# A graph layer with a routed feed-forward net on one core: x loads four pairs ahead in one row of loads, first expert weights requested earlier, one buffer cleared later

## The chip, the cores and the metric

The kernel runs on one core of a Trainium2 chip, as one launch. The metric is device time in microseconds (us). A profile is of one execution; the times are of separate runs.

The engines named below: TensorE (PE), VectorE (DVE), ScalarE (ACT), GpSimd (POOL) and SyncE (SP). SP only issues DMAs here. "PEq", "DVEq", "SPq" are the sequencers of these engines.

## The reference

The inputs are `x` (6250 nodes x 256) and 200,000 edges `src -> dst`, sorted by `dst`.

```python
xn = _layernorm(x, axis=-1)
x = x + _L0_gnn_ref(xn, src, dst, ...) + _L0_mix_ref(xn[None], ...)[0]
x = x + _L0_ffn_ref(_layernorm(x, axis=-1)[None], ...)[0]
```

- `_L0_gnn_ref`: attention over the graph, 8 heads of 32. `q` of the target node times `k` of each source node, a softmax over the edges that enter a node, the weighted sum of `v`, then a matrix `Wa`.
- `_L0_mix_ref`: `k` and `v` are the head-wise normalised rows; one 32x32 matrix per head is summed over all nodes and then applied to every row.
- `_L0_ffn_ref`: each node goes to the 2 best of 8 experts (`W1` 256x1024, gelu, `W2` 1024x256).

## The kernel before

The nodes are padded to 50 tiles of 128 rows. The work has three stages.

**Projection** (from about 30 to 335 us of the span) walks the tiles in 25 pairs. For pair i VectorE sums heads and centres the normalised rows (`hsum`, `xc`), takes the statistics of the x rows of pair i + 1 (line 1330, two instructions), finishes the head-wise variances, scales into `nh`, adds the bias to q and to k and v (`evict`, lines 1352 and 1354), and between the two evictions normalises pair i + 1 (line 1342). The rows of q, x and xn stand side by side in `stg`, a ring of `RING` = 26 tiles. `AT_RING` = 13 is the pair from which on slots of the ring are used a second time.

SP has one ordered queue. Its body for pair i is `store_pair(i)` (two stores of k and v to the table in DRAM, each after its eviction), a load of x for pair i + 2, and `stored(i)`, which waits until both stores have landed and then raises `st_free`. VectorE's eviction of k and v of pair i + 1 waits for `st_free`, since `kvst` is one buffer. From pair 11 on (`AT_RING - 2`) the load also waits on `ring_out[m]`, raised when eight scattered tiles have left the ring: tiles 0 to 7 for m = 0, 8 to 15 for m = 1, 16 to 23 for m = 2. The wait sits between `store_pair` and `stored`.

GpSimd first gathers 50 rows of edge blocks (line 408, `rows`), then 26 windows of source indices. After pair 5 VectorE waits for the 50 gathers (`rows_in`) and computes the order of the nodes (lines 1406 to 1489), which takes until 140 us. After pair 9 (`AT_MASK` = 10) VectorE fills the windows (lines 1394 and 1396) and raises `mask_ready`. GpSimd waits for that, clears `kv[0]` (line 696) and then scatters one tile after another to their sorted places (line 413), about 1.3 us each; after tiles 11, 19 and 27 it gathers eight more windows into the freed slots.

**Start of the passes** (335 to 400 us). SP loads indices, then q rows and one tile of x rows, writes a zero zone to the routed rows in DRAM (line 533), waits until that has landed (`zone_out`), and then issues the loads of the first rows (`load_first`: `rxs`, `rtag` and the first weights `rw1`) and of `rw2` and `rb2` (`load_second`). ScalarE clears `kv[1]`, `kv[2]`, `kv[3]` (line 1140) and half of `acc`, copies the first q and computes four masks (line 1136, `msk_ready`). VectorE waits for `msk_ready` and `kv_ready` and starts the first pass. TensorE needs `rw2` and `rb2` before its first products (`second(0)`), and only then raises `half_summed`, without which VectorE cannot weigh (line 1599).

**Passes** (to about 3080 us). A pass treats four groups, k = 0 to 3, in the buffers `kv[0]` to `kv[3]`. GpSimd gathers eight times 128 rows for a group (line 408); VectorE multiplies with q (1574), reduces (1578), weighs (1599); TensorE sums (908) and beside it runs one tile of experts. The first step of pass i + 1 on GpSimd waits for `rows_ready`, which VectorE raises in `place_rows`, group k = 2 (line 1738). `kv[3]` is weighed once, with weights of zero, before it is first gathered. After the passes the rest of the expert tiles are worked off.

Of the kernel before, what the change touches and what calls it, by code (L numbers as in the profile page):

```python
# [79 lines left out]
RUNS = (NT - RING) // RUN  # L80

PJ = 7
ATT = 8 * UNROLL
SPL = 10
REL = 23
# [2 lines left out]
def bcast(ap, dims):  # L88
    return ap.to_broadcast(dims)


def build(nc, a, out):
# [6 lines left out]
    with ExitStack() as root:  # L99
# [7 lines left out]
        def sem(name):  # L107
# [259 lines left out]
        names = """firsts_in kind_used fold_done kind_ready kind_ps q_ready place_ready  # L367
            tab_in mask_ready q_out pool_const w_in small_in dve_pre dve_prj dve_pjl dve_attl dve_spt dve_spl dve_re step
            act_pre pe_pre block_ready rows_in start_ready window_in sched_ready sched_out 
               xnt_ready kvst_ready st_free kv_out x_in0 x_in1 x_free var_ready std_ready  # L370
            xn_ready xt_ps hss_ready xc_ready sq_ready hstd_ready nh_ready proj_ps gram_ps mix_ready sum_diag sum_row xn_kept ffn_in b1_ps ffn_const
            kv_ready kv0_ready o_const msk_ready va_ready vb_ready half_summed summed tile_q o_idx o_winin o_kvidx o_gath o_sready o_pready
            o_vready o_sum o_qfree o_qin over_done over_ready zone_out blank_out first_ready
# [54 lines left out]
        def _(sp):  # L428
# [3 lines left out]
            def load_x(i, first):  # L432
                for b in range(2):
                    sp.dma_start(stg[:, bass.ds(2 * i + b - first, 1), D:2 * D].rearrange("p a f -> p (a f)"),
                                 a["x"][bass.ds((2 * i + b) * P, P), :]).then_inc(S[f"x_in{b}"], 16)

            load_x(0, 0)
            sp.wait_ge(S["pool_const"], 5)
            for n, r in enumerate(("rel_att", "rel_msg")):
# [17 lines left out]
            def move_pairs(lo, hi):  # L457
                with sp.Fori(lo, hi) as i:
                    store_pair(i)
                    sp.wait_ge(S["x_free"], i + 2)  # L460
                    load_x(i + 2, 0)
                    stored(i)

            sp.sem_inc(S["st_free"], 1)
            sp.wait_ge(S["x_free"], 1)
            load_x(1, 0)
            move_pairs(0, AT_START)
            sp.wait_ge(S["sched_ready"], 1)
            sp.dma_start(schedd.rearrange("(c p) w -> p c w", p=P), sch_i[:, :, :]).then_inc(S["sched_out"], 16)
# [1 line left out]
            sp.wait_ge(S["sched_out"], 16)  # L471
            sp.dma_start(sched[:, :], schedd.rearrange("(a f) w -> a (f w)", a=1)).then_inc(S["sched_out"], 16)
            sp.dma_start(rho_i[:, :], schedd[SCHED:SCHED + NPASS, 0].partition_broadcast(P)).then_inc(S["sched_out"], 16)
            move_pairs(AT_START + 1, AT_RING - 2)
            for i in range(AT_RING - 2, NT // 2):
                store_pair(i)
                if i + 2 < NT // 2:
                    sp.wait_ge(ring_out[(2 * i + 4 - RING) // RUN], 16 * RUN)
                    sp.wait_ge(S["x_free"], i + 2)
                    load_x(i + 2, RING)  # L480
                stored(i)

            def load_idx(k, entry):
# [29 lines left out]
            def load_second(e):  # L513
                sp.dma_start(rw2[:, :, :], a["L0_ffn_W2"][bass.ds(e, 1)].rearrange("e (c p) n -> p (e c) n", p=P))\
                    .then_inc(S["r_w2_in"], 16)
                sp.dma_start(rb2[:, :], a["L0_ffn_b2"][bass.ds(e, 1), :]).then_inc(S["r_w2_in"], 16)

            def load_first(row, e):
                sp.dma_start(rxs[:, :, :], xsd[bass.ds(row, TOK), 0:D].rearrange("(b p) f -> p b f", p=P))\
                    .then_inc(S["r_xs_in"], 16)  # L520
                sp.dma_start(rtag[:, :, :], xsd[bass.ds(row, TOK), D:XW].rearrange("(b p) f -> p b f", p=P))\
                    .then_inc(S["r_tag_in"], 16)
                sp.dma_start(rw1[:, :, :], a["L0_ffn_W1"][bass.ds(e, 1)].rearrange("e (c p) n -> p (e c) n", p=P))\
                    .then_inc(S["r_w1_in"], 16)

# [3 lines left out]
            for b in range(2):  # L529
                load_q(b, b + 2)  # L530
            load_tile(1)
            sp.wait_ge(S["mix_ready"], 1)
            sp.dma_start(xsd[ZONE:ZONE + TOK, :].rearrange("(b p) f -> p b f", p=P),
                         bcast(zrows[:, :].unsqueeze(1), [P, 2, XW])).then_inc(S["zone_out"], 16)
            sp.wait_ge(S["zone_out"], 16)
            sp.wait_ge(S["sel_ready"], 1)
            sp.wait_ge(S["first_ready"], 1)
            load_first(ZONE, 0)
            load_second(0)

            def second_weights(j):
                sp.wait_ge(S["r_y_ps"], j + 1)
# [5 lines left out]
            def next_expert(j):  # L548
                sp.wait_ge(S["sel_ready"], j + 2)
                sp.sem_inc(S["step"], 1)  # L550
                e = expert()
                row = sp.value_load(sel_i[0:1, 0:1], min_val=0, max_val=ZONE)
                sp.wait_ge(S["r_h_ps"], 4 * j + 4)
                sp.wait_ge(S["r_half"], j + 2)
                sp.wait_ge(S["scattered"], 32 * j + 64)
                load_first(row, e)

            def next_tile(j):
                sp.wait_ge(S["res_ps"], j + 1)
# [505 lines left out]
        def _(act):  # L1065
# [70 lines left out]
                return ac(msk[k], idx[k][:, :], ACT.Relu, scale=MASK, bias=half_skip)  # L1136

            act.dma_start(tab3[:, :, :], sqd[:, META:ROW].rearrange("(t p) w -> p t w", p=P)).then_inc(S["tab_in"], 16)
            for k in range(1, UNROLL):
                ac(kv[k][:, :, 0:2 * D], bcast(zero_col.unsqueeze(2), [P, SLOTS, 2 * D]), ACT.Copy)\  # L1140
                    .then_inc(S["vb_ready"] if k < UNROLL - 1 else S["kv_ready"], 1)
            ac(acc[:, NT // 2:, :], bcast(zero_col.unsqueeze(2), [P, NT // 2, SW]), ACT.Copy).then_inc(S["kv_ready"], 1)
            flag = act.value_load(counts[0:1, 1:2], min_val=0, max_val=1)
            with act.If(flag > 0):
# [10 lines left out]
            for k in range(UNROLL):  # L1155
                act.wait_ge(idx_in[k], 16)
                ins = empty_slots(k)
            ins.then_inc(S["msk_ready"], 1)

            def head(j):  # L1160
                act.wait_ge(S["x3_ps"], j + 1)
# [106 lines left out]
        def _(dve):  # L1268
# [67 lines left out]
            def normal_rows(i, first, pl):  # L1336
                for b in pairs:
                    dve.wait_ge(S["std_ready"], 2 * i + b + 1)
                    pl(v.reciprocal(rstd[:, b, :], rstd[:, b, :]))
                    dve.wait_ge(S["var_ready"], 2 * i + b + 1)  # L1340
                    dve.wait_ge(S["xn_kept"], 2 * i + b + 1)
                    ts(xn[:, b, :], row(i, b, 1, first), mv[:, b, 0:1], rstd[:, b, :], ALU.subtract, ALU.mult)\
                        .then_inc(S["xn_ready"], 1)
                dve.wait_ge(S["xn_ready"], 2 * i + 2)
                dve.sem_inc(S["x_free"], 1)

            def pair(i, first, first_next):
                pl = chain(dve, S["dve_pjl"], i, PJ)
# [266 lines left out]
            def tile_of(place):  # L1615
                return place // GROUPS
# [11 lines left out]
            flag = dve.value_load(counts[0:1, 1:2], min_val=0, max_val=1)  # L1628
            with dve.If(flag > 0):
                dve.wait_ge(S["o_const"], SLOTS)  # L1630
                dve.wait_ge(S["kv_ready"], 2)
                dve.sem_inc(S["dve_pre"], 1)
                dve.wait_ge(S["pe_pre"], 7)
                lo = chain(dve, S["dve_spt"])
# [130 lines left out]

            passes = dve.value_load(counts[0:1, 0:1], min_val=1, max_val=PASSES)
            dve.wait_ge(S["msk_ready"], 1)
            dve.wait_ge(S["kv_ready"], 2)
            for k in range(UNROLL):
                v.memset(shrink[k], 1.0)  # L1770
                link(v.memset(weight[k], 0.0))
            with dve.Fori(0, passes) as i:
                n = [0]
                re = chain(dve, S["dve_re"], i, REL)

                def step(ins):
                    ins.then_inc(S["dve_attl"], 1)
                    n[0] += 1
                    return n[0]

                def after(m):
                    dve.wait_ge(S["dve_attl"], i * ATT + m)

                place = {}
                for k in range(UNROLL):
                    k1, k2 = (k - 1) % UNROLL, (k - 2) % UNROLL
                    dve.wait_ge(gathered[k], 16 * SLOTS * i + 16 * SLOTS)
                    dve.wait_ge(S["tile_q"], UNROLL * i + k + 1)
                    a_prod = step(times_q(k, q_ps[:, 0:D].unsqueeze(1)))

                    if k == 0:
                        r = tile_at(i + 1)
                    if k == 1:
                        r_before = tile_at(i)
                    for part in early.get(k, ()):
                        part(i, re, r, r_before if k else None)
                    after(a_prod)
                    a_red = step(scores(k))
                    for j in ([-2, 0, -1] if k == 0 else [k]):
                        place[j] = group(UNROLL * i + 2 + j)  # L1800
                    t, t2 = tile_of(place[k]), tile_of(place[k - 2])
                    dve.wait_ge(p_ready[k1], i + 1)
                    dve.wait_ge(S["half_summed"], UNROLL * i + k + 1)
                    weigh(k1, 0).then_inc(S["va_ready"], 1)
                    after(a_red)
                    a_mask = step(mask(k, msk[k]))
                    dve.wait_ge(S["summed"], UNROLL * i + k + 1)
                    weigh(k1, 1).then_inc(S["vb_ready"], 1)
                    after(a_mask)
                    a_max = step(minus_max(k))  # L1810
                    a_acc = step(acc_scale(k2, t2))
                    after(a_max)
                    a_min = step(running(k, t))
                    after(a_acc)
                    step(acc_add(k2, t2))
                    after(a_min)
                    a_shift = step(below_max(k))
                    after(a_shift)
                    rescale(k, t).then_inc(s_ready[k], 1)
                    for part in late.get(k, ()):  # L1820
                        part(i, re, r, r_before if k else None)
                assert n[0] == ATT, n[0]
                assert re.n[0] == REL, re.n[0]
# [112 lines left out]
```

## Time and profile before

| | us |
|---|---|
| median of 3 runs | 3313.47 |
| lowest and highest | 3312.63 to 3314.89 |
| the profiled execution | 3309.98 |
| its span | 3308.3 |

| engine | busy us | share of the span |
|---|---|---|
| PE | 2607.1 | 79% |
| DVE | 2554.7 | 77% |
| POOL | 2240.6 | 68% |
| ACT | 1216.6 | 37% |

A view of waits gives, for an instruction and what released it, the sum of the waits, their number and the longest. A timeline gives start and duration of each instruction and, in brackets, the idle time before it and what ended it. The chain of waits is followed back from the last instruction of the kernel.

### The profile page before, as it was taken

What the parts mean: (1) busy time and instruction counts of PE and PEld (TensorE: products, weight loads), DVE (VectorE), ACT (ScalarE), POOL (GpSimd) and SP (SyncE); (2) the same over time, 40 slices, a digit from 0 to 9 for tenths busy, and PEclk for the clock granted to TensorE, in tenths of its full rate; (3) what the DMA queues carried; (4) which work ended last, traced back from release to release, by engine and by line L of the source; (5) the groups of instructions that cost most, each with busy time, mean ns of one, the idle gap of its engine ahead of it and who ended that gap; (6) DMA issues with size and microseconds to landing.
All of it is one profiled execution on the core that took longest, in us unless ns stands there. A gap on an engine that the chain in (4) does not pass through costs nothing.

```text
span 3308.3 us, 54643 instructions
## 1 busy us (share of the span) xinstructions
PE 2607.1 (79%) x10885; PEld 2048.3 (62%) x10886; DVE 2554.7 (77%) x6101; ACT 1216.6 (37%) x2811; POOL 2240.6 (68%) x2181
## 2 busy tenths in 40 slices
PE   6478588888877878878787888788888878878698
PEld 4244466666666666666566666666666666656587
DVE  5778688888878888888888888888888888885221
ACT  2123443344433433433443343343334334334322
POOL 6362577777777777777777777777777777772122
PEclk9789799999989998999998988898899989899899
DMA  4366677777777787777778777777777777765463
GB/s 113 68 244 218 200 239 243 239 242 237 227 247 226 220 251 227 231 235 239 219 216 246 232 214 246 214 242 229 230 232 223 235 231 228 235 204 141 131 165 59
DMA packets 409787, 704.63 MB, mean 213 GB/s; under 512 B 117910, under 2 KB 266514, under 8 KB 409626
## 3 DMA queue, kind: packets, MB, share of 16 engines
q0 software_dynamic: 170752, 464.76, 47.7%
q1 hardware_dynamic: 210538, 212.50, 20.3%
q10 hardware_dynamic: 28464, 27.03, 2.7%
q14 instruction: 24, 0.20, 0.0%
q8 instruction: 9, 0.15, 0.0%
HBM read 683.67 MB, written 75.09 MB: 229 GB/s over the span
## 4 chain that ended last, share of the span: by engine, by line
POOL 30%; issue 29%; DVE 14%; DMA 12%; PE 9%; DVEq 3%; SPq 1%; POOLq 1%; ACT 0%; ACTq 0%
POOL kv L408 26%; DMA kv<-kv_table,idx 6%; POOL out L417 3%; PE ps_h L1050 2%; PE ps_y L1059 2%; DMA stg<-x 2%; DVEq L1613 2%; POOL routed_rows L413 2%; DVE prod L1574 1%; PE ps_out L951 1%; DMA routed_rows<-xrow,rowi 1%; DVE wv L1599 1%; PE ps_sum L908 1%; DVE kvst L1354 1%; DMA idx<-sorted_rows 1%
## 5 line engine op out<-in xcount | busy, mean ns | idle before, releaser
L408 POOL DMA_INDIRECT kv<-kv_table,idx x1760 | 1767.6, 1004 | 539.9 <-issue 519.8
L908 PE MATMUL ps_sum<-wv,ident 128*128 128x264 f32 x3536 | 961.3, 432 | 373.0 <-DVE wv L1599 373.0
L908 PEld LDWEIGHTS ps_sum<-wv,ident 128*128 128x128 f32 x3536 | 739.6, 214 | 573.7 <-DVE wv L1599 432.8
L1574 DVE TENSOR_TENSOR prod<-kv,q_ps 128x2048 f32<-128x2048 f32 x220 | 502.5, 2284 | 283.2 <-DMA kv<-kv_table,idx 269.0
L1599 DVE TENSOR_TENSOR wv<-kv,soft_ps 128x1056 f32<-128x1056 f32 x442 | 550.6, 1246 | 4.3 <-PEq L1010 4.3
L1578 DVE TENSOR_REDUCE ex<-prod 128x64 f32<-128x2048 f32 x220 | 501.9, 2282 | 14.9 <-DVE rmine L1715 12.8
L951 PE MATMUL ps_out<-rw,rhid 128*128 128x256 f32 x1904 | 513.1, 430 | 0.0
L951 PEld LDWEIGHTS ps_out<-rw,rhid 128*128 128x128 f32 x1904 | 401.9, 217 | 110.2 <-issue 46.8
L944 PE MATMUL ps_hid<-rxst,rw 128*128 128x256 f32 x1888 | 426.9, 379 | 0.0
L944 PEld LDWEIGHTS ps_hid<-rxst,rw 128*128 128x128 f32 x1888 | 354.1, 190 | 45.7
L1123 ACT COPY m_tab<-nmax 128x8 f32 x220 | 43.9, 199 | 658.0 <-DVE corr L1593 650.8
L1173 ACT ACT_TABLE_LOAD x114 | 146.3, 1283 | 350.5 <-PE ps_hid L944 333.4
L417 POOL DMA_INDIRECT out<-ryst,rtok x96 | 155.1, 1615 | 117.4 <-DVE ryst L1708 71.5
L1124 ACT ACT_TABLE_LOAD x165 | 211.7, 1283 | 0.8
L1173 ACT ACTIVATE rhid<-ps_hid,b 128x256 f32<-128x256 f32 x472 | 186.0, 475 | 15.3 <-PE ps_hid L944 13.9
L413 POOL DMA_INDIRECT routed_rows<-xrow,rowi x120 | 122.1, 1018 | 66.1 <-issue 40.6
L1164 ACT ACTIVATE rxst<-ps_hid 128x512 f32<-128x512 f32 x59 | 35.3, 598 | 352.9 <-PE ps_hid L969 352.9
L417 POOL DMA_INDIRECT out<-yst,slot_tok x22 | 34.3, 1561 | 161.9 <-DVE yst L1912 73.0
L958 PE MATMUL ps_turn<-ident,x 128*128 128x128 f32 x118 | 29.4, 336 | 129.3 <-ACT x L1201 129.2
L949 PE MATMUL ps_out<-rb,ones 1*128 1x256 f32 x238 | 93.7, 477 | 21.4 <-DMA rb<-L_ffn_b 14.3
L1132 ACT COPY q_ps<-qst 128x256 f32<-128x256 f32 x221 | 86.0, 389 | 64.9 <-DVE prod L1574 64.8
L958 PEld LDWEIGHTS ps_turn<-ident,x 128*128 128x128 f32 x118 | 13.6, 156 | 151.8 <-ACT x L1201 151.3
(375 smaller groups left out, 3312.0 us busy)
## 6 DMA issues: line engine op xcount, KB each, us to landing
rw<-L_ffn_W SPq DMA_DIRECT2D x120, 1024.0 KB, 7.9
qst<-sorted_rows SPq DMA_DIRECT2D x222, 128.0 KB
kv<-kv_table,idx POOLq DMA_INDIRECT x1760
w_all<-L_ffn_W ACTq DMA_DIRECT2D x16, 1024.0 KB, 8.1
fx<-sorted_rows SPq DMA_DIRECT2D x60, 256.0 KB
rxs<-routed_rows SPq DMA_DIRECT2D x60, 256.0 KB, 3.6
kv_table<-kvst SPq DMA_DIRECT2D x50, 256.0 KB
stg<-x SPq DMA_DIRECT2D x50, 128.0 KB, 2.7
```

Of the source, the lines that this page charges most:

```text
L408: pool.indirect_dma_start(out=dst_ap, out_offset=None, in_=table, in_offset=bass.IndirectOffsetOnAxis(ap=idx_ap, axis=0), bounds_check=bou ...
L413: pool.indirect_dma_start(out=table, out_offset=bass.IndirectOffsetOnAxis(ap=idx_ap, axis=0), in_=src_ap, in_offset=None, bounds_check=bou ...
L417: pool.indirect_dma_start(out=table, out_offset=bass.IndirectOffsetOnAxis(ap=idx_ap, axis=0), in_=src_ap, in_offset=None, bounds_check=bou ...
L908: ins = mm(ps_sum[k % 2][:, 0:SW], ident[:, :], wv[:, s * SW:(s + 1) * SW], start=(s == 0), stop=(s == SLOTS - 1))
L944: ins = mm(ps_hid[q % 2][:, h, :], rw1[:, c, c0:c0 + P], rxst[:, c, :], start=(c == 0), stop=(c == HALVES - 1), skip_group_check=True)
L949: mm(ps_out[:, b * D:(b + 1) * D], ones[0:1, :], rb2[:, :], start=True, stop=False)
L951: ins = mm(ps_out[:, b * D:(b + 1) * D], rhid[:, c, b * P:(b + 1) * P], rw2[:, c, :], start=False, stop=(c == HC - 1))
L1124: ac(weight[k], ex[k][:, :], ACT.Exp)
L1173: ins = ac(rhid[:, c, :], ps_hid[q % 2][:, h, :], ACT.Gelu, bias=b1[:, bass.ds(e * HC + c, 1)])
L1574: return tt(prod[:, :].rearrange("p (s f) -> p s f", s=SLOTS), kv[k][:, :, 0:D], bcast(q, [P, SLOTS, D]), ALU.mult)
L1578: return red(ex[k][:, :], prod[:, :].rearrange("p (a d) -> p a d", d=DK), X, ALU.add)
L1599: return tt(wv[:, :].rearrange("p (s d h) -> p s d h", s=SLOTS, h=H)[:, sl], kv[k][:, sl, D:KVW].rearrange("p s (d h) -> p s d h", h=H), b ...
```

## The change

Three edits.

1. Loads of x run four pairs ahead (`LEAD` = 4) and are held in order by a wait for the load before (`next_x`); the semaphore `x_free` is gone. The wait on `ring_out` moves with them, from pair 11 to pair 9.
2. The loads of the first `rw1`, `rw2` and `rb2` are issued right after `mix_ready`, ahead of the write of the zero zone; the rows `rxs` and `rtag` stay behind it.
3. `kv[3]` is cleared after the masks and `msk_ready`; VectorE waits for that clear in the passes, at k = 0, ahead of the weighing, and no longer ahead of the passes.

```diff
+LEAD = 4
...
+            def next_x(i, first):
+                for b in range(2):
+                    sp.wait_ge(S[f"x_in{b}"], 16 * i)
+                load_x(i, first)
...
                 with sp.Fori(lo, hi) as i:
                     store_pair(i)
-                    sp.wait_ge(S["x_free"], i + 2)
-                    load_x(i + 2, 0)
+                    next_x(i + LEAD, 0)
                     stored(i)

             sp.sem_inc(S["st_free"], 1)
-            sp.wait_ge(S["x_free"], 1)
-            load_x(1, 0)
+            for i in range(1, LEAD):
+                next_x(i, 0)
             move_pairs(0, AT_START)
...
-            move_pairs(AT_START + 1, AT_RING - 2)
-            for i in range(AT_RING - 2, NT // 2):
+            move_pairs(AT_START + 1, AT_RING - LEAD)
+            for i in range(AT_RING - LEAD, NT // 2):
                 store_pair(i)
-                if i + 2 < NT // 2:
-                    sp.wait_ge(ring_out[(2 * i + 4 - RING) // RUN], 16 * RUN)
-                    sp.wait_ge(S["x_free"], i + 2)
-                    load_x(i + 2, RING)
+                if i + LEAD < NT // 2:
+                    sp.wait_ge(ring_out[(2 * (i + LEAD) - RING) // RUN], 16 * RUN)
+                    next_x(i + LEAD, RING)
                 stored(i)
...
             sp.wait_ge(S["mix_ready"], 1)
+            load_first_weights(0)
+            load_second(0)
             sp.dma_start(xsd[ZONE:ZONE + TOK, :].rearrange("(b p) f -> p b f", p=P),
                          bcast(zrows[:, :].unsqueeze(1), [P, 2, XW])).then_inc(S["zone_out"], 16)
             sp.wait_ge(S["zone_out"], 16)
             sp.wait_ge(S["sel_ready"], 1)
             sp.wait_ge(S["first_ready"], 1)
-            load_first(ZONE, 0)
-            load_second(0)
+            load_rows_of(ZONE)
...
-            for k in range(1, UNROLL):
-                ac(kv[k][:, :, 0:2 * D], bcast(zero_col.unsqueeze(2), [P, SLOTS, 2 * D]), ACT.Copy)\
-                    .then_inc(S["vb_ready"] if k < UNROLL - 1 else S["kv_ready"], 1)
+            def clear(k):
+                return ac(kv[k][:, :, 0:2 * D], bcast(zero_col.unsqueeze(2), [P, SLOTS, 2 * D]), ACT.Copy)
+
+            for k in range(1, UNROLL - 1):
+                clear(k).then_inc(S["vb_ready"], 1)
...
             ins.then_inc(S["msk_ready"], 1)
+            clear(UNROLL - 1).then_inc(S["kv_ready"], 1)
...
                 dve.wait_ge(S["xn_ready"], 2 * i + 2)
-                dve.sem_inc(S["x_free"], 1)
...
             dve.wait_ge(S["msk_ready"], 1)
-            dve.wait_ge(S["kv_ready"], 2)
...
                     t, t2 = tile_of(place[k]), tile_of(place[k - 2])
+                    if k == 0:
+                        dve.wait_ge(S["kv_ready"], 2)
                     dve.wait_ge(p_ready[k1], i + 1)
```

`load_first` is split into `load_rows_of` (`rxs`, `rtag`) and `load_first_weights` (`rw1`); within the passes both are called one after the other, as before.

## Rows read from the trace of the kernel before

**Rows 1.** The page's chain that ended last, shares of the span by engine.

```profile
POOL 30%; issue 29%; DVE 14%; DMA 12%; PE 9%; DVEq 3%; SPq 1%; POOLq 1%; ACT 0%; ACTq 0%
```

**Rows 2.** Waits, 0 to 450 us: engine, line, releaser: us in total, times, longest.

```profile
DVE st L1330 <- DMA stg<-x: 41.8, 24, 3.8
```

**Rows 3.** Timeline of DVE, pairs 6 and 7: start us, us, instruction, idle before.

```profile
140.38 0.74 DVE L1358 TENSOR_REDUCE hsum<-xn 128x8 f32<-128x256 f32 x2 [0.50 <-DVE rowi L1489]
...
145.23 0.68 DVE L1354 TENSOR_TENSOR kvst<-ps_kv,bias 128x512 f32<-128x512 f32 x1
...
148.16 0.73 DVE L1358 TENSOR_REDUCE hsum<-xn 128x8 f32<-128x256 f32 x2
...
151.94 0.43 DVE L1330 BATCH_NORM_STATS2 st<-stg 128x6 f32 x1 [2.04 <-DMA stg<-x]
...
155.14 0.68 DVE L1354 TENSOR_TENSOR kvst<-ps_kv,bias 128x512 f32<-128x512 f32 x1
```

**Rows 4.** Waits of DVE, first from 30 to 97 us, then from 138 to 177.

```profile
DVE st L1330 <- DMA stg<-x: 13.3, 6, 3.1
...
DVE st L1330 <- DMA stg<-x: 5.7, 3, 2.0
```

**Rows 5.** Timeline of POOL, the last of the 50 gathers of edge blocks.

```profile
84.88 1.08 POOL L408 DMA_INDIRECT rows<-dst,block_i  x1 [0.30 <-issue]
```

**Rows 6.** Timeline of DVE, the first instruction that reads those blocks.

```profile
97.04 6.82 DVE L1406 TENSOR_TENSOR rows<-rows,node_f 128x6400 int32<-128x6400 int32 x1
```

**Rows 7.** Timeline of POOL: scatters of tiles 7 and 15 out of the ring.

```profile
194.68 0.98 POOL L413 DMA_INDIRECT sorted_rows<-stg,place_i  x1 [0.30 <-issue]
...
215.88 0.98 POOL L413 DMA_INDIRECT sorted_rows<-stg,place_i  x1 [0.30 <-issue]
```

**Rows 8.** The view of the tensor `sorted_rows`, 0 to 340 us: its scatters' landing.

```profile
DMA to landing us min/median/max: 3.1/4.1/5.6
```

**Rows 9.** Timeline of DVE: first k and v eviction of pair 10, start of pair 11.

```profile
189.04 0.68 DVE L1354 TENSOR_TENSOR kvst<-ps_kv,bias 128x512 f32<-128x512 f32 x1
...
192.11 0.74 DVE L1358 TENSOR_REDUCE hsum<-xn 128x8 f32<-128x256 f32 x2
```

**Rows 10.** Timeline of SP: the two loads of x issued after pair 10.

```profile
193.25 1.63 SPq L434 DMA_DIRECT2D stg<-x  x2
```

**Rows 11.** Waits of SP's queue, 192 to 216 us.

```profile
SPq L455 <- DMA kv_table<-kvst: 2.8, 2, 2.1
```

**Rows 12.** Timeline of SP at the start of the passes.

```profile
348.58 0.43 SPq L533 DMA_DIRECT2D routed_rows<-zrows  x1
353.85 0.39 SPq L519 DMA_DIRECT2D rxs<-routed_rows  x1
...
355.83 1.55 SPq L516 DMA_DIRECT2D rb<-L_ffn_b  x1
```

**Rows 13.** The chain of waits in order of time, 328 to 425 us: start us, us, what.

```profile
355.83 13.25 DMA rb<-L_ffn_b
```

**Rows 14.** Timeline of ACT: the three clears.

```profile
340.72 10.62 ACT L1140 ACTIVATE kv<-small 128x4096 f32<-128x4096 f32 x3 [8.38 <-DVEq L1545]
```

**Rows 15.** Timeline of DVE in the first pass: first product, first weighing, first gate.

```profile
360.61 2.29 DVE L1574 TENSOR_TENSOR prod<-kv,q_ps 128x2048 f32<-128x2048 f32 x1 [0.35 <-DVE soft_ps L1771]
...
370.51 1.26 DVE L1599 TENSOR_TENSOR wv<-kv,soft_ps 128x1056 f32<-128x1056 f32 x1 [4.25 <-PEq L1010]
...
380.52 0.17 DVE L1695 TENSOR_TENSOR lg<-ps_turn,bgb 128x8 f32<-128x8 f32 x1 [6.15 <-PE ps_turn L963]
```

**Rows 16.** Timeline of POOL: the first instruction of the second pass.

```profile
398.27 1.02 POOL L413 DMA_INDIRECT routed_rows<-xrow,rowi  x1 [14.23 <-DVE rowi L1738]
```

**Rows 17.** Windows: us, PE, PEld, DVE, ACT, POOL busy, granted clock, DMA share, GB/s.

```profile
355.00:370.00 15.00, 0.79 (x2) 0.49 (x2) 5.99 (x13) 4.37 (x7) 11.65 (x12) 0.50 1.01 350
```

**Rows 18.** The page's costliest groups: busy us, mean ns, idle before and its releaser.

```profile
L408 POOL DMA_INDIRECT kv<-kv_table,idx x1760 | 1767.6, 1004 | 539.9 <-issue 519.8
L1574 DVE TENSOR_TENSOR prod<-kv,q_ps 128x2048 f32<-128x2048 f32 x220 | 502.5, 2284 | 283.2 <-DMA kv<-kv_table,idx 269.0
```

More of the change, by code:

```diff
@@ L369, in build @@
             act_pre pe_pre block_ready rows_in start_ready window_in sched_ready sched_out
-               xnt_ready kvst_ready st_free kv_out x_in0 x_in1 x_free var_ready std_ready
+               xnt_ready kvst_ready st_free kv_out x_in0 x_in1 var_ready std_ready
             xn_ready xt_ps hss_ready xc_ready sq_ready hstd_ready nh_ready proj_ps gram_ps mix_ready sum_diag sum_row xn_kept ffn_in b1_ps ffn_const
@@ L516, in load_second, with load_rows_of @@
                 sp.dma_start(rb2[:, :], a["L0_ffn_b2"][bass.ds(e, 1), :]).then_inc(S["r_w2_in"], 16)
-            def load_first(row, e):
+            def load_rows_of(row):
                 sp.dma_start(rxs[:, :, :], xsd[bass.ds(row, TOK), 0:D].rearrange("(b p) f -> p b f", p=P))\
@@ L522, in load_first, with load_first_weights @@
                     .then_inc(S["r_tag_in"], 16)
+            def load_first_weights(e):
                 sp.dma_start(rw1[:, :, :], a["L0_ffn_W1"][bass.ds(e, 1)].rearrange("e (c p) n -> p (e c) n", p=P))\
@@ L555, in next_expert @@
                 sp.wait_ge(S["scattered"], 32 * j + 64)
-                load_first(row, e)
+                load_rows_of(row)
+                load_first_weights(e)
             def next_tile(j):
@@ L1630, in _ @@
                 dve.wait_ge(S["o_const"], SLOTS)
-                dve.wait_ge(S["kv_ready"], 2)
+                dve.wait_ge(S["kv_ready"], 1)
                 dve.sem_inc(S["dve_pre"], 1)
@@ L1767, in _ @@
             dve.wait_ge(S["msk_ready"], 1)
-            dve.wait_ge(S["kv_ready"], 2)
             for k in range(UNROLL):
```

## The prediction

> **What bounds the kernel now.** I began with the chain of waits of the page [rows 1]. GpSimd and issue time lead it, which is the passes; DMA has 12%. In the passes GpSimd is idle before its gathers for nothing but issue, and VectorE waits 269.0 us for gathered rows [rows 18]. The reader should see that the passes are paced by GpSimd's issue and that no edit here shortens that; the two stages ahead of them do not overlap the passes, so a microsecond won there moves all that follows.
>
> Next the waits of the first 450 us. One row is about the loads of x: VectorE stood 41.8 us in 24 waits [rows 2]. The timeline of two neighbouring pairs shows that this is on the path. Pair 6 had its x long before and takes 148.16 - 140.38 = 7.78 us; pair 7 waits 2.04. From the start of a pair to its first eviction of k and v it is 4.85 us without the wait and 6.98 with it [rows 3]. The difference, 2.13, is the wait and 0.09 more, so nothing else comes due when the wait goes: ScalarE's squares are ready.
>
> Last the start of the passes, as a timeline of each engine. VectorE has its first product at 360.61 and then stands 4.25 us until TensorE's sequencer has passed its first expert products at 370.51 [rows 15]. Those waited for `rb2`, issued at 355.83 and 13.25 us on its way [rows 12, 13].
>
> **The change part by part: loads of x.** A load is issued at the same place, at the end of pair i, but is needed in pair i + 3 and not in pair i + 1, two pairs or some 16 us later. The longest wait seen was 3.8 [rows 2]. All 41.8 us of waits go. The same bytes move, in a little less time. SP gets two satisfied waits more per pair, of no measurable length in the rows; it sleeps between pairs. The three extra loads at the start are issued while SP has nothing to do and are not needed until pair 0. Three things then take some of it back.
>
> First, the edge blocks. Up to pair 5 the waits that go are 13.3 us [rows 4], so VectorE wants the blocks at 97.04 - 13.3 = 83.7 [rows 6]. But the last of GpSimd's 50 gathers, which started from the input alone, is issued at 84.88 [rows 5]. Its landing isn't shown; the nearest rows are the scatters, 3.1 to 5.6 us [rows 8]. I take 3.1, since a gather of edge blocks moves less than a scattered tile: 88.0. New wait 4.3 us (bounds 2.3, if it has landed when its issue ends at 85.96, and 6.8). The stage from there to 140 us has no wait for x. With 5.7 us in pairs 7 to 9 [rows 4] the end of pair 9 is 13.3 + 5.7 - 4.3 = 14.7 us earlier.
>
> Second, the ring. The load for pair 13 goes into the slots of tiles 0 and 1, so SP waits for the scatters of tiles 0 to 7. It used to do so after pair 11 and found them landed. Now it does so after pair 9, and these scatters can't start before GpSimd has seen the windows filled, which also comes after pair 9. Behind SP's wait is queued `stored(9)`, and VectorE's first k and v eviction of pair 10 waits for it. In new time: tile 7's scatter is issued at 194.68 - 14.7 = 180.0 [rows 7], lands 4.1 later [rows 8], SP issues two loads in 1.63 [rows 10], so `st_free` rises at 185.7. The eviction was due at 189.04 - 14.7 = 174.3 [rows 9]. VectorE stands 11.4 us (10.4 to 12.9 by the landing). This is a new wait and takes back more than a quarter of the gain. It comes once: the second wait of this kind, before the load for pair 17, is now after pair 13, which ends about three pairs of 8 us, or 24 us, after pair 10, and that at 185.7 + 192.11 - 189.04 = 188.8: near 213; tile 15 is scattered at 215.88 - 14.7 = 201.2 and landed by 205.3 to 206.8 [rows 7, 8]. The third stands four further pairs on, in the same way.
>
> Third, the stores. `st_free` also waits for the landing of k and v. After pair 10 SP finished its loads at 194.88 and waited up to 2.1 more, so `st_free` rose at 197.0 [rows 10, 11]; with no wait for x the eviction of pair 11 would be due at 192.11 + 4.85 = 196.96 [rows 3, 9]. That is level. The other wait of that stretch is 0.7. I cost it at nothing, with 0.1 us in most and up to 1 us in each of the 20 pairs without that cover as the other end.
>
> GpSimd's chain of scatters moves with the filling of the windows, by 14.7 us, and would be the bound if VectorE overtook it; VectorE is 11.4 us behind that mark, so it is not. The projection stage gains 41.8 - 4.3 - 11.4 = 26.1 us.
>
> **Weights and clear.** `rb2` used to follow the zero write (348.58), its landing (5.27 us later, at 353.85) and the rows [rows 12]. Now it is issued where the zero write was, behind `rw1` and `rw2`: two issues and 0.5 us each, as before. The shift is 355.83 - 349.6 = 6.2 us, on top of the stage's gain. The DMA engines are full here, share 1.01 at 350 GB/s [rows 17], so earlier weights compete with the gathers of group 0; but the rows and the zero write, 0.5 MB, now stand behind and not ahead, so I keep 13.25 us for the way (10 to 16).
>
> VectorE must be there too. It waits for `msk_ready`; one clear less ahead of the masks is 10.62 / 3 = 3.54 us [rows 14]. Its first product is then at 357.1 and it wants to weigh at 366.26 - 3.54 = 362.7, ahead of TensorE's 370.51 - 6.2 = 364.3. So TensorE still sets it and the whole 6.2 us count; with either of these two edits alone it would be 4.25 and 0. The late clear ends at the time at which the masks used to end, some 359.4, and VectorE asks for it at 362.7: free. In later passes the wait is satisfied, once in each of 220 / 4 = 55 passes, behind a reduction of 2.28 us on VectorE; between 0 and 0.1 us each, and VectorE has 269.0 us of waits for gathers to hide it in [rows 18]. I take nothing.
>
> Behind the weights in SP's queue stand the zero write, its wait, then the loads of `rxs` and of indices. Their cover: `rxs` is needed when the gate has been computed, 380.52 - 6.2 = 374.3 [rows 15]. The weights land at 362.9. If the zero write starts only then and takes 5.27, and `rxs` another 5.27 with 0.4 of issue, `rxs` is there at 373.8. That is 0.5 us ahead.
>
> The rows show the zero write landing in 5.27 us with nothing large ahead of it [rows 12]. The Trainium skill, "DMA: Bandwidth & Descriptors", section "Queues, rings and completion order", says that SP owns one row of rings and that on each DMA engine descriptors are consumed in ring order. By this rule the zero write can't overtake the two megabytes; without it the zero write would land at 354 and nothing here would be at stake. The sum is the same by both; the rival below is not.
>
> GpSimd's second pass starts on VectorE's `rowi`, 14.23 us after it went idle [rows 16], so it moves by the whole 6.2. Sum: 26.1 + 6.2 = 32.3 us. Against the profiled execution 3309.98 - 32.3 = 3277.7; the median of the runs stands 3.5 us above that execution, so 3281.2.
>
> **The rivals.** *Rows late* (15%): the zero write or `rxs` needs the weights' 13.25 us and not 5.27, because gathers fill the engines too [rows 13, 17]. Then `rxs` lands 8 us later and the start gains nothing: 26.1 alone, 3287. For it: the cover is 0.5 us. Against: the zero write before crossed in 5.27 beside the same gathers [rows 12].
>
> *Stores take the place of x* (9%): `st_free` is late by 0.5 to 1 us in some 20 pairs. 10 to 20 us are given back: 3291 to 3301. For it: the pair after 10. Against: the other wait beside it, 0.7 us, leaves 1.4 us of room [rows 11].
>
> *No stall at the ring* (5%): if I read the order in SP's queue wrong, or `st_free` is ahead, 11.4 us more, but then GpSimd's chain is the bound for part of it: 3270 to 3274.
>
> *Slower* (4%): the added wait at the head of the passes. It stands on VectorE ahead of the weighing; if it keeps the sequencer from running ahead, it delays `rowi` and so GpSimd. It has 55 places; from 32.3 / 55 = 0.59 us per pass on the kernel is slower than before, at 1 us it is 3336. Against: VectorE waits 269.0 / 55 = 4.9 us per pass for gathers, which covers it.
>
> *The change doesn't do what it says* (2%): the waits for x stay, because DMAs land late by load and not by lead. Then 6.2 only, 3307.
>
> **How the numbers follow.** The forecast, 3281, has 60%, with a range of its own of 3276 to 3288 from the bounds above (2.3 to 6.8, 10.4 to 12.9, the way of the weights). What is left, 5%, is a shift in the passes of some microseconds either way. The range to hold 8 in 10 takes in *rows late* and the near end of the stores and the ring: 3273 to 3293. Within 0.2% (6.6 us, about what a measurement of this kernel can tell from no change) lies the change that does nothing and part of the slower case: 3%. Slower 4%. Faster 93%.
>
> **What would show it.** In the profile after: no waits of line 1330 on x, or under 2 us in sum; a wait of about 4 us of line 1406 on `rows`; one wait of about 11 us of line 1354 in pair 10, with SP's queue on line 434 waiting for a scatter; the last pair starting 26 us earlier than before. At the start of the passes, `rb2` on its way while `acc` is cleared, the first weighing 32 us earlier than before, the second pass of GpSimd near 366. It is wrong if line 1354 waits in many pairs, if ScalarE waits for `rxs` in the first pass longer than before, or if the passes themselves have another length.

## The result and the profile after

The changed kernel takes 3282.45 us (median of 4 runs, 3271.74 to 3285.14), the kernel before in the same comparison 3314.18. The ratio is 0.9896, 95% interval 0.9872 to 0.9921: 31.7 us less. Forecast were 3281 and a range of 3273 to 3293. The profiled execution took 3271.74, with a span of 3270.0; it is the fastest of the four, so 10.7 us below the median. Its span is 38.3 us shorter than the one of before, and that has to be split into what the change did and what this execution had by chance.

Waits of VectorE from 0 to 450 us, after. The columns are those of [rows 2].

```profile
DVE kvst L1364 <- SPq L461: 11.5, 3, 10.0
...
DVE rows L1416 <- DMA rows<-dst,block_i: 5.3, 1, 5.3
...
DVE stg L1362 <- DVE xn L1353: 0.8, 5, 0.2
```

The row of [rows 2] has no counterpart: line 1341, the statistics of x, does not wait for x once. Two waits have come in its place, for the stores of k and v (`st_free`) and for the edge blocks.

Timeline of VectorE, after: the first reader of the edge blocks, then pair 10 between its two evictions, then the last pair. They answer to [rows 6] and [rows 9].

```profile
88.91 6.82 DVE L1416 TENSOR_TENSOR rows<-rows,node_f 128x6400 int32<-128x6400 int32 x1 [5.30 <-DMA rows<-dst,block_i]
...
174.29 0.41 DVE L1362 TENSOR_TENSOR stg<-ps_q,bias 128x256 f32 x1
184.72 0.69 DVE L1364 TENSOR_TENSOR kvst<-ps_kv,bias 128x512 f32<-128x512 f32 x1 [10.02 <-SPq L461]
...
295.46 0.74 DVE L1368 TENSOR_REDUCE hsum<-xn 128x8 f32<-128x256 f32 x2
```

Timeline of SP's queue around that wait, and of GpSimd: the scatter of tile 7.

```profile
160.93 2.56 SPq L457 DMA_DIRECT2D kv_table<-kvst  x2
183.78 0.84 SPq L435 DMA_DIRECT2D stg<-x  x2
```

```profile
180.01 0.98 POOL L414 DMA_INDIRECT sorted_rows<-stg,place_i  x1 [0.30 <-issue]
```

SP has issued the stores of pair 9 (160.93) and then nothing for 20 us: it waits for the ring. The scatter of tile 7 is issued at 180.01, SP goes on 3.77 us later, and VectorE 0.9 us after SP. The last pair starts 28.0 us earlier than before (323.48 there).

The start of the passes, after: SP's queue, VectorE and GpSimd, as in [rows 12, 15, 16].

```profile
322.17 1.84 SPq L520 DMA_DIRECT2D rb<-L_ffn_b  x1
324.06 0.40 SPq L541 DMA_DIRECT2D routed_rows<-zrows  x1
336.60 0.37 SPq L523 DMA_DIRECT2D rxs<-routed_rows  x1
```

```profile
329.13 2.29 DVE L1584 TENSOR_TENSOR prod<-kv,q_ps 128x2048 f32<-128x2048 f32 x1 [0.34 <-DVE soft_ps L1780]
...
336.27 1.25 DVE L1609 TENSOR_TENSOR wv<-kv,soft_ps 128x1056 f32<-128x1056 f32 x1 [1.50 <-PEq L1018]
...
346.30 0.17 DVE L1705 TENSOR_TENSOR lg<-ps_turn,bgb 128x8 f32<-128x8 f32 x1 [6.16 <-PE ps_turn L971]
```

```profile
363.89 1.02 POOL L414 DMA_INDIRECT routed_rows<-xrow,rowi  x1 [10.33 <-DVE rowi L1748]
```

GpSimd begins its second pass at 363.89, where it was 398.27: 34.4 us earlier. From there to the end of the span it is 3270.0 - 363.9 = 2906.1 us, and before it was 3308.3 - 398.3 = 2910.0. The page's row of the passes answers to [rows 18]:

```profile
L1584 DVE TENSOR_TENSOR prod<-kv,q_ps 128x2048 f32<-128x2048 f32 x220 | 502.4, 2284 | 285.8 <-DMA kv<-kv_table,idx 271.7
```

The passes are what they were. Whether the 3.9 us by which they are shorter here belong to the change is the first thing that I asked the chip.

I use three marks from here on. *Projection*: start of the last pair. *Start*: from there to the first instruction of GpSimd's second pass (before 398.27 - 323.48 = 74.8 us, after 68.4). *Passes*: from that instruction to the end. Each mark is of one profiled execution. The experiments ran in three groups, each beside the kernel before, whose median was 3316.13 us for e1 to e4, 3310.92 for e5 to e8 and 3313.80 for e9 to e12. Across groups only the distance from it can be compared.

### The profile page after: what moved, and what is told of

The parts are those of the page before. It is cut to its first block, busy times and chain, and to the rows that moved or that the text cites. A ratio compares the mean times of both kernels' runs of the same rounds, so it can differ in the third digit from the quotient of the medians.

```text
span 3270.0 us, 54621 instructions
## 1 busy us (share of the span) xinstructions
PE 2594.4 (79%) x10885; PEld 2038.2 (62%) x10886; DVE 2551.0 (78%) x6101; ACT 1211.2 (37%) x2811; POOL 2240.1 (69%) x2181
## 4 chain that ended last, share of the span: by engine, by line
issue 31%; POOL 29%; DVE 14%; DMA 11%; PE 9%; DVEq 4%; POOLq 1%; SPq 1%; ACT 0%; ACTq 0%
POOL kv L409 24%; DMA kv<-kv_table,idx 7%; PE ps_h L1058 2%; PE ps_y L1067 2%; POOL out L418 2%; DVEq L1623 2%; POOL routed_rows L414 2%; DMA routed_rows<-xrow,rowi 2%; POOL rows L409 2%; DVE prod L1584 1%; PE ps_out L959 1%; DVE wv L1609 1%; PE ps_hid L952 1%; DVEq L1693 1%; DMA out<-ryst,rtok 1%
## 5 line engine op out<-in xcount | busy, mean ns | idle before, releaser
L1184 ACT ACTIVATE rhid<-ps_hid,b 128x256 f32<-128x256 f32 x472 | 185.4, 474 | 15.1 <-PE ps_hid L952 13.7
L418 POOL DMA_INDIRECT out<-yst,slot_tok x22 | 34.4, 1562 | 162.3 <-DVE yst L1923 72.0
```

What stands on the lines that cost most here:

```text
L418: pool.indirect_dma_start(out=table, out_offset=bass.IndirectOffsetOnAxis(ap=idx_ap, axis=0), in_=src_ap, in_offset=None, bounds_check=bou ...
L1184: ins = ac(rhid[:, c, :], ps_hid[q % 2][:, h, :], ACT.Gelu, bias=b1[:, bass.ds(e * HC + c, 1)])
```

## The experiments

**The change once more, and its parts**

e1 is the changed kernel without an edit.

> The changed kernel as it is, once more. Theory (the gain is made before the passes and carried to the end): the first instruction of GpSimd's second pass again stands at 363 to 365 us of the span (398.27 before, 363.89 in the first profile after), and the median is 3280 to 3285. Rival (the passes themselves became shorter by about 4 us, since the first profiled span was 38.3 us shorter and the front only 34.4): the stretch from that instruction to the end is again 2906 us, where before had 2910; theory says it is 2910 give or take 8, by chance either way.

3281.53 us (3278.28 to 3287.54), ratio 0.9902 (0.9885 to 0.9918). Second pass at 365.80, 0.8 later than the expected 363 to 365, since the start took 70.8 us and not 68.4; passes 2910.8 us in a span of 3276.6. The 3.9 us of the first profile did not come back. Over all twelve experiments the passes took between 2906.8 and 2917.8 us, before 2910.0, with no relation to what was changed ahead of them. So the gain is made before the passes and carried.

e2 has only the loads of x of the change.

```diff
             sp.wait_ge(S["mix_ready"], 1)
-            load_first_weights(0)
-            load_second(0)
...
             load_rows_of(ZONE)
+            load_first_weights(0)
+            load_second(0)
```

and the three clears and VectorE's wait for them as before.

> Only the loads of x four pairs ahead; first weights and the clear of the fourth buffer as before. Theory: the last pair starts 28 us earlier than before (at 295.5), the second pass on GpSimd 28 us earlier (at 370.3), the time 28 us below before: 3286. Rival (the two parts share their gain, since earlier weights help only where the projection is shorter): the second pass starts 34 us earlier with this part alone.

3289.93 us, ratio 0.9922 (0.9905 to 0.9938), against 3316.13 before in the same comparison: 26.2 less. Projection 294.9, 28.6 earlier than before; second pass at 373.03, 25.2 earlier and not 28. The start took 78.1 us and not 74.8: `rb2` is issued 33.4 us after the last pair starts and not 32.4, is on its way for some 14.7 us (issue at 328.32, TensorE's first product at 343.02) and not 13.4, and TensorE's row from there to the gate takes 12.3 us and not 11.3. The parts do not share their gain: this part alone does not bring the 34 us of the rival.

e3 has only the other two edits; x two pairs ahead.

> Only the earlier weights and the later clear; x two pairs ahead as before. Theory: projection as before (last pair at 323.5), the second pass on GpSimd 6.3 us earlier (at 392.0), the time 6 us below before: 3308. Rival (same as above): less than 3 us.

3303.63 us, ratio 0.9970 (0.9953 to 0.9986). Projection 322.2, start 390.80 - 322.17 = 68.6. The start is 6.2 us shorter, as expected. The medians differ by 12.5, with 5 to 16 by the interval. The mark of the second pass accounts for 7.5; where the rest comes from is not shown.

**Who sets the start: weights or masks**

e9 is the kernel before with the weights' loads moved and nothing else; e10 is the kernel before with `kv[3]` cleared behind the masks, VectorE's wait for that clear moved with it, and nothing else:

```diff
-            for k in range(1, UNROLL):
+            for k in range(1, UNROLL - 1):
...
             ins.then_inc(S["msk_ready"], 1)
+            clear(UNROLL - 1).then_inc(S["kv_ready"], 1)
...
-            dve.wait_ge(S["kv_ready"], 2)
...
+                    if k == 0:
+                        dve.wait_ge(S["kv_ready"], 2)
```

> The kernel before with the first weights issued earlier and nothing else. From the start of the last pair to the first instruction of GpSimd's second pass the kernel before had 74.8 us, the kernels with both edits 68.4 to 72.5. Theory (with the weights 6.2 us earlier VectorE's own work, held up by the masks behind three clears, is the later one): 4.25 us less than before, 70.5, and VectorE's first weighing has no wait for TensorE's sequencer. Rival (TensorE's own row of products, which begins with the weights and ends at the gate, sets the second pass, not the weighing): 68.6, the whole 6.2.

3306.56 us, ratio 0.9978 (0.9968 to 0.9987). Start 390.51 - 321.48 = 69.0. That is near the rival's 68.6, but executions of one kernel differ by as much as the two accounts do; the timelines decide. VectorE in e9:

```profile
364.35 1.24 DVE L1603 TENSOR_TENSOR wv<-kv,soft_ps 128x1056 f32<-128x1056 f32 x1
...
372.76 0.17 DVE L1699 TENSOR_TENSOR lg<-ps_turn,bgb 128x8 f32<-128x8 f32 x1 [4.54 <-PE ps_turn L967]
```

and TensorE:

```profile
361.24 1.19 PE L953 MATMUL ps_out<-rb,ones 1*128 1x256 f32 x2 [8.32 <-DMA rb<-L_ffn_b]
```

The weighing waits for nobody, 5.73 us after the product at 358.62; this half of my theory held. But it is not what the second pass waits for. TensorE's products begin at 361.24 and the gate is at 372.76, 11.5 us later; before it was 369.21 and 380.52, 11.3. That row on TensorE starts with the weights, does not contain the weighing, and ends where VectorE waits next. So the rival holds.

> The kernel before with the fourth buffer cleared behind the masks and nothing else. Theory: VectorE starts its first product 3.5 us earlier and then waits for TensorE 3.5 us longer, 7.8 and not 4.25; the same stretch is 74.8 give or take the 1.5 us by which the weights' way differs between executions, the time as before, 3311 to 3317. Rival (the clears delay the gathers, so one less ahead of them helps): the stretch is below 72.

3314.57 us, ratio 1.0004 (0.9991 to 1.0017), start 397.85 - 322.11 = 75.7. VectorE's first weighing:

```profile
370.10 1.25 DVE L1602 TENSOR_TENSOR wv<-kv,soft_ps 128x1056 f32<-128x1056 f32 x1 [8.72 <-PEq L1010]
```

Counted from the last pair, the product came 3.5 us earlier, and the wait grew from 4.25 to 8.72, not 7.8: `rb2` took 15.1 us here. The third edit brings nothing that shows, alone or with the second: e3 with it has 68.6, e9 without it 69.0.

**The wait in pair 10**

e4 takes the rise of `st_free` out from behind the wait for the ring:

```diff
                 store_pair(i)
+                stored(i)
                 if i + LEAD < NT // 2:
                     sp.wait_ge(ring_out[(2 * (i + LEAD) - RING) // RUN], 16 * RUN)
                     next_x(i + LEAD, RING)
-                stored(i)
```

> The changed kernel with SP's wait for the landing of k and v, and its raise of st_free, ahead of the wait for the ring and of the load of x, in the pairs from 9 on. Theory (VectorE's 10.0 us in pair 10 stand behind the order of SP's queue, not behind the scatter itself): that wait is gone, the last pair starts 10 us earlier than in the changed kernel (at 285.5), the time is 3272. Rival (GpSimd's chain of scatters and gathers is the bound behind it): the wait comes back in a later pair as a wait on x, on the window gathers or in GpSimd's own chain, the last scatter moves by less than 4 us and the time is 3279 or more.

3282.02 us, ratio 0.9896 (0.9879 to 0.9912); the last pair starts as in the changed kernel, at 294.7. The theory fell, and so did the rival's account of it. VectorE's timeline in e4:

```profile
191.93 0.69 DVE L1364 TENSOR_TENSOR kvst<-ps_kv,bias 128x512 f32<-128x512 f32 x1 [8.81 <-SPq L461]
```

Pair 10 now passes, and pair 11 waits 8.81. The stores of pair 10 stand in the same queue behind the same wait; SP sends them at 186.15, after the load at 185.11, and pair 11 needs them landed. So what counts is when the queue is free again. Two runs vary just that. e5 asks later:

```diff
-LEAD = 4
+LEAD = 3
```

> The changed kernel with x loaded three pairs ahead and not four, so SP asks for the ring after pair 10 and not after pair 9. What e4 left: VectorE's wait of 10 us moved to pair 11 and shrank to 8.8 only. New theory (SP's whole queue is blocked until tile 7 has been scattered and landed, near 183; whoever needs the next store waits for it): the wait is the time between that moment, plus the loads and the landing, and the pair that needs st_free. With lead 3 it falls in pair 11 and is 3 us; no wait for x comes back; the last pair starts 7 us earlier than in the changed kernel, at 288. Rival (GpSimd's chain of scatters bounds the stage, so where SP waits is of no account): the last pair stays at 295.

3277.25 us (before 3310.92 there), ratio 0.9897 (0.9882 to 0.9912). The wait for `st_free` is 4.2 us and not 10.1 (3 expected), no wait for x comes back, the last pair starts at 288.6. From the first read of the edge blocks to the last pair it is 199.4 us and in e1 206.7: 7.2 less, as expected. But the start is 72.5 us, so the second pass, at 361.07, is only 4.7 us ahead of e1's and 2.8 ahead of the first profile's. The times show no gain over the change: 33.7 us below before, where the changed kernel had 31.7 and, in e1, 34.6. e6 lets the scatters start earlier:

```diff
-AT_START, AT_MASK = 6, 10
+AT_START, AT_MASK = 6, 8
```

> The changed kernel with the windows filled after pair 7 and not after pair 9, so that GpSimd's scatters start two pairs, 15.6 us, earlier. Theory of e5: tile 7 has landed near 168.5, SP asks near 167.3, VectorE does not wait in pair 10, the last pair starts at 285.5 and the time is 3272. Rival (the wait in pair 10 has another cause than the scatters): 10 us stay in one pair and the last pair starts at 295.

3275.07 us, ratio 0.9890 (0.9875 to 0.9905). The wait of 10 us is gone:

```profile
DVE kvst L1364 <- SPq L461: 2.5, 2, 1.6
DVE stg L1362 <- PE ps_kv L874: 2.3, 5, 0.6
```

(waits of VectorE, 140 to 302 us). But the last pair starts at 289.4 and not 285.5. From the edge blocks to the last pair it is 199.8, 6.8 less than in e1 where the two waits differ by 7.6. Of the 3.9 us that are missing, 2.5 are the two waits that are left, and 1.2 lie ahead of the order of the nodes, whose first read is at 89.6 here and 88.4 in e1. Pairs 9, 10 and 11, which now run beside GpSimd's scatters, take 8.9, 9.0 and 8.0 us, where pairs without scatters beside them take 7.7; but pair 9 has 1.0 us of waits on TensorE in it and pair 10 0.9 us for `st_free`. What the scatters themselves cost is at most a few tenths per pair, and no run isolates it. The median of e6 is only 2.2 below e5's, within their spreads.

**Does the added wait in the passes cost?**

e7 drops the `if k == 0`, so that VectorE has the satisfied wait in each of the four groups.

> The changed kernel with VectorE's satisfied wait for the clear in all four groups of a pass and not in one, three more in each of 55 passes. Theory (it is hidden behind a reduction of 2.28 us): the passes, from the first instruction of GpSimd's second pass to the end, have 2906 to 2918 us as in the four runs of this change and its parts, the median is 3278 to 3286. Rival (it keeps VectorE's sequencer from running ahead, 0.1 us or more each): 165 more make it 16 us or more slower, 3298 and up.

3281.51 us, ratio 0.9906 (0.9892 to 0.9919), passes 2911.0 us. 165 more waits cost nothing that shows against a spread of some 6 us either way, so each costs less than some 0.04 us.

**The order in SP's queue**

e8 issues the zero write ahead of the first weights; its landing is still waited for behind them.

> The changed kernel with the write of the zero zone issued ahead of the first weights and not behind them; its landing is still waited for behind them. Theory (SP's loads are taken up in the order of issue on each DMA engine, so the zero write behind the weights landed with them, 12.4 us after its issue, against 5.27 before): the zero write lands 5 to 6 us after its issue, the weights 0.5 us later than in the changed kernel by their issue, the second pass on GpSimd stays at 364 to 366. Rival (12.4 us came from the gathers that fill the DMA engines): the zero write takes 10 us or more here too.

One execution, 3278.55 us. SP's queue in e8:

```profile
322.77 0.43 SPq L539 DMA_DIRECT2D routed_rows<-zrows  x1
...
324.35 2.37 SPq L520 DMA_DIRECT2D rb<-L_ffn_b  x1
328.51 0.64 SPq L523 DMA_DIRECT2D rxs<-routed_rows  x1
```

The zero write has landed when `rxs` is issued: 5.7 us at most, against 12.5 in the changed kernel (324.06 to 336.60). In turn `rxs` is now behind the weights, and by the view of that tensor it lands 12.8 us after its issue; in the changed kernel, issued when the weights had landed, 3.3 (in e1 4.4, and 14.4 for the zero write). GpSimd's gathers ran beside all of these. It is the place behind the two megabytes that costs. The second pass came at 369.46 and not at the expected 364 to 366: the last pair started at 297.1, and the start was 72.4 us, with `rb2` on its way for 15.3. From one execution I can't say whether the edit has a part in that.

**Two versions beyond the change**

e11 is lead 3, the windows filled after pair 8 and the order of the nodes computed after pair 6:

```diff
-LEAD = 4
+LEAD = 3
-AT_START, AT_MASK = 6, 10
+AT_START, AT_MASK = 7, 9
```

> Lead 3, the windows filled after pair 8, and the order of the nodes computed after pair 6 and not after pair 5, so that the edge blocks have landed when VectorE asks. Theory: no wait for the edge blocks (1.5 to 5.3 us in the kernels so far) and none for st_free over 1 us (4.2 with lead 3); the last pair starts at 281 to 283 (288.6 in e5), the time is 5 to 6 us below e5's distance from before: 39 us below before. Rival (the rows of GpSimd's scatters, which now begin earlier, take VectorE's and TensorE's time, as in e6, where pairs took 8.9 us beside them): 286 or later.

3268.61 us (before 3313.80 there), ratio 0.9856 (0.9841 to 0.9872). No wait for the edge blocks; the last pair at 282.4, as expected. For `st_free` there are two waits, 1.9 us in all, the longer one 1.5 and so above the 1 us expected. The time is 45.2 us below before, 42 to 53 by the interval, and not 39; the second pass, at 355.27, is 43.0 earlier. The 39 was reckoned from e5's median.

e12 adds to it an earlier place for the weights in SP's queue:

```diff
-            for k in range(UNROLL):
-                sp.wait_ge(idx_in[k], 16)
...
-            load_tile(1)
             sp.wait_ge(S["mix_ready"], 1)
             load_first_weights(0)
             load_second(0)
+            load_tile(1)
+            for k in range(UNROLL):
+                sp.wait_ge(idx_in[k], 16)
```

> The same, and in SP's queue the first weights go ahead of the load of the first x tile and of the wait for the indices. Theory (the weights' issue still sets the start of the passes): rb2 is issued 4.5 us earlier, some 23 us after the last pair starts and not 27.4; the stretch from the last pair to the second pass is 66 to 68 us, the time 4 us below e11. Rival (behind the earlier weights the gathers of group 0 land later, and VectorE's first product waits for them, or the x tile is late for its transposes): a new wait of VectorE on gathered rows of 2 us or more, and less than 2 us gained.

3259.97 us, ratio 0.9840 (0.9822 to 0.9859): the fastest, 1.6% below before. `rb2` is issued at 304.07, 22.5 us after the last pair starts and not 27.0, and the start is 349.96 - 281.61 = 68.35 us where e11 had 72.9. VectorE's first product waits for no gather:

```profile
315.28 2.29 DVE L1583 TENSOR_TENSOR prod<-kv,q_ps 128x2048 f32<-128x2048 f32 x1 [0.34 <-DVE soft_ps L1779]
```

The start is 4.5 us shorter, as expected; the median of 8.6 below e11's has more than that in it, which the spreads of the two (3264.48 to 3271.74 and 3257.84 to 3271.1) can hold.

## Why the prediction was right, and where it was not

**The loads of x.** "All 41.8 us of waits go": they did.

**The edge blocks.** 4.3 us (2.3 to 6.8) said, 5.3 measured, and 1.5 to 5.2 in the other runs with lead 4, once below the range. The first read starts between 88.4 and 89.6 in all of these with `AT_START` = 6: GpSimd's gathers fix it, and what varies is when VectorE arrives. e11 shows that it was a wait for the order of the work and not work: one pair moved ahead of it and it is gone.

**The ring.** 11.4 us said, 10.4 to 12.9 as bounds; 10.0 measured, and 10.1 to 10.2 in e1, e2, e7 and e8. The mechanism was right. The terms were too large: I gave tile 7's landing 4.1 us and SP's two loads 1.63; they took 3.77 and 0.84. That it is the queue and not the place of `stored` I had not seen, and my first remedy (e4) failed on it.

**The stores.** Costed at nothing. 11.5 - 10.0 = 1.5 us in two waits in the first profile, none to 0.7 in the repeats. The rival did not come up.

**The sum of the projection.** 26.1 said, 28.0 measured. Single executions scatter here: the last pair starts at 321.5 to 323.5 in the four kernels with x two pairs ahead (before, e3, e9, e10) and at 294.9 to 297.1 in five with the change's loads and order of work (the first profile, e1, e2, e7, e8), and the means differ by 26.6. So part of the 28.0 is chance. In the first profile, by the waits it would be 41.8 - 5.3 - 11.5 = 25.0; 3.0 us are missing from my list. Pair 6 waits for x in neither kernel and took 7.78 us before [rows 3] and takes 139.91 - 132.26 = 7.65 now. The same pair takes 7.78 to 7.79 us in the four kernels with x two pairs ahead and 7.65 to 7.66 in the eight others that have it in this place. 0.13 us in 24 pairs would be 3.1. What differs in this pair in VectorE's program is one semaphore increment, `x_free`, between the wait for its own `xn` and the second eviction; the waits of line 1352 on line 1342 were 5.2 us in 24 times in the view of [rows 2] and are 0.8 in 5. I had counted that instruction nowhere. No run isolates it: every kernel without the increment also loads x further ahead.

**The start.** 6.2 us said. The first profile has 6.36, e3 6.2 and e9 5.8, but the same kernel in e1 only 4.0, and e7, which does not differ from it up to there but for satisfied waits, 3.2. The three have 70.3 us in the mean, before and e10 75.3: some 5.0 us. What differs is the way of `rb2`, from its issue to TensorE's first product 12.8 us in the first profile, 14.6 in e1, 15.0 in e7 (13.25 was said, 10 to 16 as bounds), and TensorE's row behind it, 11.3, 11.8 and 12.3 us. The first sixteen products of that row (line 959) take 5.33 us in the first profile, at a granted clock of 0.69, and 6.30 in e7, at 0.58; the second sixteen take 3.72 in both, at 1.00, the higher of the clock's two levels. Ahead of the row TensorE had stood idle for 8.0 and 10.2 us. The step that failed is "So TensorE still sets it and the whole 6.2 us count; with either of these two edits alone it would be 4.25 and 0". The weights alone bring all of it (e9), and the clear nothing (e10). I had followed the first wait that VectorE has on TensorE, 4.25 us in front of the weighing, and not the next one, 6.15 us in front of the gate [rows 15], which both kernels have and which took up all that the weighing gained or lost in these runs (4.54 us of it are left in e9, where the weighing comes last). With both edits together TensorE's row is the later one by either reading, so the total came out in spite of this step, and that was luck.

**The cover of the rows.** I put `rxs` at 373.8 against a need at 374.3. The zero write landed not 5.27 us after the weights but right behind them: by SP's queue at 336.6 with the weights at 335, and `rxs` 3.3 later, 6 us ahead of the gate at 346.3. It did not start anew once they had landed. The prediction cited the rule for this from the Trainium skill ("DMA: Bandwidth & Descriptors", "Queues, rings and completion order": descriptors are consumed in ring order). The trace agrees: the zero write lands in 5.7 us ahead of the weights (e8) and in 12.5 behind them. In the rival *rows late* (15%) the zero write or `rxs` takes the weights' 13.25 us. The zero write did, but those 12.5 us ran beside the weights and not after them, so the 8 us of delay did not come.

**The passes.** *Slower* is excluded by e7. The passes carried the gain with a spread of some 6 us either way. That is part of why the profiled execution lay 10.7 us under the median: against e1 and e7 its passes are 4.8 us shorter and its start 2.7.

**The whole.** Up to the second pass 32.3 us were said, and the first profile, e1 and e7 have 34.4, 32.5 and 30.5. The sum is nearer than its terms, in the same three: the ring cost 10.1 and not 11.4, the start brought 5.0 and not 6.2, the waits of the q evictions on the normalised rows (5.2 us in [rows 2]'s view), which no term has, became more than 4 us shorter. These errors cancel in part.

## What to carry to other kernels

A load issued earlier from an in-order queue takes its waits along. Ask for each wait in front of it what is queued behind, and whether the thing waited for moves earlier too; here the ring's wait moved up two pairs and the scatters did not. A lead of 3 already takes away every wait for x, and the projection ends some 7 us earlier than with a lead of 4, though the whole times do not tell the two apart. A gain at a first wait is real only if the next wait on the same path shrinks with it: follow the later engine's own row from its input to its last output before pricing an edit on the other one.

## What was not expected of the hardware

A semaphore increment alone on VectorE, between a wait and an instruction that is ready, goes with 0.13 us per turn of a loop of 7.7 us (pair 6, four kernels with it and eight without); that it is the cause is not shown. A wait that is already satisfied, behind a reduction of 2.28 us, goes with nothing (e7). And the same passes, with the same input, differ by 11 us between the executions of the twelve experiments (2906.8 to 2917.8), with no relation to the edits ahead of them, which sets what a single profile can tell of a change ahead of them.
